# Attention and a routed expert layer on one core: expert biases added on VectorE, norms applied on ScalarE, and new instruction orders on four engines

**Trace summary.** The page is one execution under the profiler, slowest core; times in us unless marked ns, Lnnn a source line. Parts: engine busy times, 40 slices in busy tenths (PEclk is TensorE's granted clock), DMA queues, the critical chain, the costliest instruction groups (busy, mean ns, idle before and its releaser), DMA issues.

```text
span 1104.5 us, 19617 instructions
## 1 busy us (share of the span) xinstructions
PE 862.9 (78%) x7018; PEld 630.3 (57%) x7018; DVE 465.8 (42%) x1429; ACT 445.9 (40%) x782; POOL 347.8 (31%) x380
## 2 busy tenths in 40 slices
PE   2578887777797979788989898789787888888900
PEld 1356665565575757557666666566565555556600
DVE  2545566566544444455444454544334240101011
ACT  2155654464463545435445454453433422222200
POOL 2000144233131313131325252424244535203265
PEclk9989888888897888968898989888787965555555
DMA  2115533502131313122323132223232535333322
GB/s 76 47 32 204 191 118 136 210 23 62 51 105 46 106 35 100 52 69 67 91 70 105 57 105 66 78 65 90 70 106 70 155 109 148 102 95 103 110 76 67
DMA packets 99745, 101.32 MB, mean 92 GB/s; under 512 B 11568, under 2 KB 78144, under 8 KB 99648
## 3 DMA queue, kind: packets, MB, share of 16 engines
q1 hardware_dynamic: 81248, 63.93, 19.9%
q0 software_dynamic: 8192, 16.79, 5.1%
q10 hardware_dynamic: 10208, 19.33, 4.7%
HBM read 55.58 MB, written 44.43 MB: 91 GB/s over the span
## 4 chain that ended last, share of the span: by engine, by line
PE 66%; DVE 16%; ACT 7%; issue 6%; POOL 3%; DMA 1%; SPq 0%; ACTq 0%; POOLq 0%; DVEq 0%
PE ps L1167 7%; PE ps L1156 7%; PE ps L1142 7%; PE ps L1153 6%; PE ps L1070 6%; PE ps L1003 6%; PE ps L989 4%; PE ps L1114 3%; PE ps L1135 3%; PE ps L1124 3%; POOL yg L460 3%; DVE xn L781 2%; PE ps L1118 2%; ACT qexp L542 2%; PE ps L1062 2%
## 5 line engine op out<-in xcount | busy, mean ns | idle before, releaser
L448 POOL DMA_INDIRECT xbin<-xs,idx x128 | 125.1, 977 | 217.7 <-DVE idx L828 183.3
L905 DVE TENSOR_TENSOR yr<-ps,x 128x256 f32<-128x256 f32 x99 | 42.0, 424 | 335.4 <-PE ps L1167 333.8
L460 POOL DMA_INDIRECT yg<-ybin,idy x128 | 125.1, 977 | 143.1 <-DVE part L898 106.9
L601 ACT ACTIVATE hb<-ps,wt 128x256 f32<-128x256 f32 x99 | 46.9, 474 | 199.2 <-PE ps L1156 199.1
L408 POOL TENSOR_TENSOR ve<-mv,eps_s 128x4 f32<-128x4 f32 x32 | 6.4, 201 | 346.7 <-DVE mv L736 346.7
L872 DVE TENSOR_REDUCE smax<-ps 128x8 f32<-128x512 f32 x128 | 87.1, 680 | 65.9 <-PE ps L1070 65.9
L989 PE MATMUL ps<-cst,pr 128*128 128x128 f32 x512 | 90.4, 305 | 21.8 <-ACT prT L520 21.8
L520 ACT ACTIVATE prT<-ps 128x512 f32<-128x512 f32 x128 | 76.4, 597 | 74.1 <-PE ps L989 73.1
L1070 PEld LDWEIGHTS ps<-kexp,qexp 64*128 64x128 f32 x1024 | 97.2, 262 | 3.8
L1070 PE MATMUL ps<-kexp,qexp 64*128 64x128 f32 x1024 | 96.2, 348 | 0.0
L989 PEld LDWEIGHTS ps<-cst,pr 128*128 128x128 f32 x512 | 67.4, 158 | 45.8 <-issue 25.4
(11 more groups left out here) (126 smaller groups left out, 1304.6 us busy)
## 6 DMA issues: line engine op xcount, KB each, us to landing
wt<-in_wcat SPq DMA_DIRECT2D x99, 192.5 KB, 2.4
xbin<-zero ACTq DMA_DIRECT2D x8, 2304.0 KB, 11.7
xr<-xbin SPq DMA_DIRECT2D x99, 128.0 KB, 2.1
ybin<-yr SPq DMA_DIRECT2D x99, 128.0 KB, 1.8
xin<-in_x SPq DMA_DIRECT2D x16, 256.0 KB, 2.7
cT<-in_ctxT SPq DMA_DIRECT2D x16, 256.0 KB, 2.8
part<-in_x SPq DMA_DIRECT2D x16, 256.0 KB, 2.8
out<-part SPq DMA_DIRECT2D x16, 256.0 KB, 2.9
```

The lines of the kernel that those rows point to most:

```text
L448: pool.indirect_dma_start(out=xbin[GROUP_OF[r] % 2], out_offset=bass.IndirectOffsetOnAxis(ap=idx[:, r, k, i:i + 1], axis=0), in_=xs[:, k, ...
L460: pool.indirect_dma_start(out=yg[:, combined.index(c) % 2, k, i, :], out_offset=None, in_=ybin[GROUP_OF[c]], in_offset=bass.IndirectOffset ...
```

**Starting point.**

- time, median of 3 (lowest to highest): 1107.55 us (1107.16 to 1110.38)
- profiled execution: its time, its span: 1106.32 us, 1104.5 us
- mean granted TensorE clock: 0.789 of full speed
- TensorE matmuls, busy: 862.9 us (78%)
- TensorE weight loads (beside the matmuls): 630.3 us (57%)
- VectorE: 465.8 us (42%)
- ScalarE: 445.9 us (40%)
- GpSimd: 347.8 us (31%)
- DMA: 101.32 MB, mean 92 GB/s

**Reference program.**

```python
x = x + tanh(g_xattn) * attention(layernorm(x), ctx, ctx, mask, wq, bk, ...)
# the expert layer, on xt = layernorm(x) as 8192 rows of 128:
scores = softmax(xt @ gate_w.T)
top_vals, idx = top_k(scores, 2)
xs = xt[:, None, :] * top_vals[:, :, None]
for e in range(8):
    mask = (idx == e)
    h  = silu(xs @ w1[e].T + b1[e])
    x2 = h @ w2[e].T + b2[e]
    x3 = xs @ w3[e].T + b3[e]
    y  = y + sum(x2 * x3 * mask, axis=1)
z = silu(xt @ sw1.T) * (xt @ sw2.T) @ sw3.T
x = x + tanh(g_ffn) * (y + z)
```

**Change tried.**

- The biases b3 and b2 are no longer matmuls. They lie, repeated for all 128 partitions, behind each expert's weights (`wcat`, 641 values a row in place of 385), and one VectorE instruction per tile adds both to the 512 columns of x3 and x2 in PSUM (`tile_x3_x2`). The product x3 * x2 moves to GpSimd (`tile_out`), and the copy of x3 by ScalarE goes; the tanh factor is applied when gathered rows are added (`combine`).
- The w3 matmul moves from `tile_up` to `tile_down`, and the tile's transposes share a PSUM bank with the first matmul; x3 and x2 share the other.
- LayerNorm's application, (x - mean) * rstd, moves from VectorE (`tensor_scalar`) to ScalarE (Identity with scale and bias); VectorE computes only the offset -mean * rstd.
- The instruction orders of TensorE, ScalarE, VectorE, GpSimd and of the DMA queue are new: a chunk begins and ends within four steps (c0 to c3 below), a step has six tiles throughout, `pr` has one buffer in place of two, weights have six buffers in place of four. Set-up on VectorE now comes ahead of the first LayerNorm statistics, and scatters and gathers are issued in four parts.

Below is the core of the diff, with the new order of TensorE; the other three orders are left out.

```diff
-WROW = 3 * P + 1
+WROW = 5 * P + 1
...
+SLOTS = 6
...
+            def tile_out(t):
+                pool.wait_ge(v_x32, t + 1)
+                if t >= 3:
+                    pool.wait_ge(*stored(t - 3))
+                pool.tensor_tensor(yr[:, t % 3, :, :], x32[:, t % 2, 0, :, :], x32[:, t % 2, 1, :, :], ALU.mult).then_inc(s_mul, 1)
...
+            def ln1(f):
+                act.wait_ge(v_nm1, f + 1)
+                if f:
+                    act.wait_ge(p_xt, f)
+                for i in range(CT):
+                    last = act.activation(xn1[:, i, :], xin[:, f % 2, i, :], ACT.Identity, bias=nm1[:, i:i + 1],
+                                          scale=rs1[:, i:i + 1])
+                last.then_inc(s_xn1, 1)
+
+            def ln2(d):
+                act.wait_ge(v_nm2, d + 1)
+                if d >= 2:
+                    act.wait_ge(p_x2t, d - 1)
+                    act.wait_ge(s_xs, at(d - 2, 2, 2))
+                for i in range(CT):
+                    last = act.activation(xn2[:, d % 2, i, :], part[:, d % PARTS, i, :], ACT.Identity,
+                                          bias=nm2[:, i:i + 1], scale=rs2[:, i:i + 1])
+                last.then_inc(s_xn2, 1)
...
             def tile_x(t):
                 act.wait_ge(p_tx, t + 1)
-                if t >= 3:
-                    act.wait_ge(p_g, t - 2)
-                act.activation(xc[:, t % 3, :], ps[:, TB, 0:T], ACT.Copy).then_inc(a_xc, 1)
+                if t >= 4:
+                    act.wait_ge(p_x2, t - 3)
+                act.activation(xc[:, t % 4, :], ps[:, TA, 0:T], ACT.Copy).then_inc(a_xc, 1)
 
             def tile_h(t):
                 act.wait_ge(p_g, t + 1)
                 if t >= 2:
                     act.wait_ge(p_x2, t - 1)
-                act.activation(hb[:, t % 2, :], ps[:, TA, 0:T], ACT.Silu, bias=b1(t)).then_inc(a_h, 1)
-                if t >= 2:
-                    act.wait_ge(v_prod, t - 1)
-                act.activation(x3[:, t % 2, :], ps[:, TA, T:2 * T], ACT.Copy, scale=tgf[:, 0:1]).then_inc(a_x3, 1)
...
+            def offset1(f):
...
+                dve.scalar_tensor_tensor(nm1[:, :], mv1[:, :, 0], -1.0, rs1[:, :], ALU.mult, ALU.mult).then_inc(v_nm1, 1)
...
             def combine(c):
-                k = combined.index(c)
                 dve.wait_ge(s_gat[c], 16 * 2 * CT)
                 x1 = part[:, c % PARTS, :, :]
-                link(dve.tensor_tensor(x1, x1, yg[:, k % 2, 0, :, :], ALU.add))
-                dve.tensor_tensor(x1, x1, yg[:, k % 2, 1, :, :], ALU.add).then_inc(v_comb, 1)
-
-            def tile_prod(t):
+                for i in range(2):
+                    last = dve.scalar_tensor_tensor(x1, gathered(c)[:, i, :, :], tgf[:, 0:1], x1, ALU.mult, ALU.add)
+                    if not i:
+                        link(last)
+                last.then_inc(v_comb, 1)
+
+            def tile_x3_x2(t):
                 dve.wait_ge(p_x2, t + 1)
-                dve.wait_ge(a_x3, t + 1)
-                if t >= 3:
-                    dve.wait_ge(*stored(t - 3))
-                dve.tensor_tensor(yr[:, t % 3, :, :].rearrange("p a d -> p (a d)"), ps[:, TB, T:2 * T], x3[:, t % 2, :],
-                                  ALU.mult).then_inc(v_prod, 1)
...
-            def tile_x(t, q):
+            def tile_x(t, up):
+
                 pe.wait_ge(s_xr[t % RING], 16 * (t // RING + 1))
                 if t:
                     pe.wait_ge(a_xc, t)
-                if done(q - 2):
-                    pe.wait_ge(v_prod, done(q - 2))
+                if done(up):
+                    pe.wait_ge(a_h, done(up))
                 for i in range(TP):
-                    last = pe.transpose(ps[:, TB, P * i:P * i + P], xr[:, t % RING, i, :], ident)
+                    last = pe.transpose(ps[:, TA, P * i:P * i + P], xr[:, t % RING, i, :], ident)
                 last.then_inc(p_tx, 1)
 
-            def bias_rows(o, t, k, stop=False):
-
-                g = tile_group(t)
-                j = t - FIRST_TILE[g]
-                pe.matmul(o.rearrange("p (a d) -> p a d", a=TP), which[:, g, j:j + 1].broadcast_to([2 * E, P]),
-                          bc(b32_r[:, k, :], 1, TP), start=True, stop=False)
-
-            def tile_up(t):
-                pe.wait_ge(s_wt[t % RING], 16 * (t // RING + 1))
-                pe.wait_ge(a_xc, t + 1)
+            def tile_up(t, rows):
+
+                pe.wait_ge(s_wt[t % WRING], 16 * (t // WRING + 1))
+                pe.wait_ge(a_xc, done(rows))
                 if t:
-                    pe.wait_ge(a_x3, t)
-                if t == FIRST_TILE[tile_group(t)]:
-                    pe.wait_ge(v_tab, tile_group(t) + 1)
-                    pe.wait_ge(s_ready, 3)
-                pe.matmul(ps[:, TA, 0:T], w1(t), xc[:, t % 3, :], start=True, stop=True)
-                bias_rows(ps[:, TA, T:2 * T], t, 0)
+                    pe.wait_ge(a_h, t)
+                pe.matmul(ps[:, TA, T:2 * T], w1(t), xc[:, t % 4, :], start=True, stop=True).then_inc(p_g, 1)
+
+            def tile_down(t):
+                pe.wait_ge(a_h, t + 1)
+                if t:
+                    pe.wait_ge(v_x32, t)
                 for i in range(TP):
-                    last = pe.matmul(ps[:, TA, T + P * i:T + P * i + P], xc[:, t % 3, P * i:P * i + P], w3(t), start=False,
-                                     stop=(i == TP - 1))
-                last.then_inc(p_g, 1)
-
-            def tile_down(t, q):
-                pe.wait_ge(a_h, t + 1)
-                pe.wait_ge(a_xc, done(q + 1))
-                if t:
-                    pe.wait_ge(v_prod, t)
-                bias_rows(ps[:, TB, T:2 * T], t, 1)
+                    pe.matmul(ps[:, TB, P * i:P * i + P], xc[:, t % 4, P * i:P * i + P], w3(t), start=True, stop=True)
                 for i in range(TP):
                     last = pe.matmul(ps[:, TB, T + P * i:T + P * i + P], hb[:, t % 2, P * i:P * i + P], w2(t),
-                                     start=False, stop=(i == TP - 1))
+                                     start=True, stop=True)
                 last.then_inc(p_x2, 1)
...
+            def step(s):
+                c0, c1, c2, c3, q = s, s - 1, s - 2, s - 3, SLOTS * s
+                if live(c2):
+                    probs_t(c2, 7)
+                if q - 5 in TILE_AT:
+                    tile_x(TILE_AT[q - 5], q - 6)
+                if live(c3):
+                    shared_second(c3, 0)
+                if live(c1):
+                    probs_t(c1, 0)
+                if q - 4 in TILE_AT:
+                    tile_x(TILE_AT[q - 4], q - 6)
+                if q - 6 in TILE_AT:
+                    tile_down(TILE_AT[q - 6])
+                if q - 3 in TILE_AT:
+                    tile_x(TILE_AT[q - 3], q - 6)
+                if live(c3):
+                    rank(c3)
+                    shared_first(c3, 1)
+                if q - 5 in TILE_AT:
+                    tile_up(TILE_AT[q - 5], q - 3)
+                if live(c2):
+                    pv(c2, 1)
+                if q - 4 in TILE_AT:
+                    tile_up(TILE_AT[q - 4], q - 3)
+                if live(c0):
+                    x_t(c0)
+                if live(c3):
+                    shared_second(c3, 1)
+                if q - 2 in TILE_AT:
+                    tile_x(TILE_AT[q - 2], q - 4)
+                if live(c0):
+                    queries(c0)
+                if q - 3 in TILE_AT:
+                    tile_up(TILE_AT[q - 3], q - 2)
+                if q - 5 in TILE_AT:
+                    tile_down(TILE_AT[q - 5])
+                if live(c2):
+                    o_t(c2)
+                if live(c1):
+                    scores(c1, 3)
+                if q - 4 in TILE_AT:
+                    tile_down(TILE_AT[q - 4])
+                if q - 2 in TILE_AT:
+                    tile_up(TILE_AT[q - 2], q - 2)
+                if live(c3):
+                    z(c3)
+                if live(c1):
+                    probs_t(c1, 1)
+                if live(c0):
+                    keys(c0)
+                if live(c2):
+                    attn_out(c2)
+                if q - 1 in TILE_AT:
+                    tile_x(TILE_AT[q - 1], q - 2)
+                if live(c1):
+                    probs_t(c1, 2)
+                if live(c0):
+                    scores(c0, 0)
+                if live(c1):
+                    probs_t(c1, 3)
+                if live(c0):
+                    values(c0)
+                if q - 3 in TILE_AT:
+                    tile_down(TILE_AT[q - 3])
+                if live(c1):
+                    pv(c1, 0)
+                    probs_t(c1, 4)
+                if live(c0):
+                    scores(c0, 1)
                 if q in TILE_AT:
-                    tile_up(TILE_AT[q])
+                    tile_x(TILE_AT[q], q - 2)
+                if live(c2):
+                    x2_t(c2)
+                if q - 2 in TILE_AT:
+                    tile_down(TILE_AT[q - 2])
+                if live(c1):
```

(246 more changed lines are left out.)

522 lines of the change are left out of this document (178 added, 344 removed).

**Effect.** Change in run time: -29.7%.

The kernel after takes 777.05 us (median; 776.48 to 781.21) against 1107.36 us in the same comparison: ratio 0.7032, 95% interval 0.6998 to 0.7066. The span falls from 1104.5 to 779.4 us, TensorE's busy time from 862.9 to 625.0 us, and its mean granted clock rises from 0.789 to 0.922.

A forecast was written before the change was run, and what follows sets the result against it. TensorE was taken to set the time where the change acts, with 66% of the chain of waits. 1107.5 - 77 (bias matmuls) - 11 (norms) + 14 (stalls, set-up) gave 1033 us, 8 times in 10 between 990 and 1075.

The forecast's parts named there:

- The bias matmuls hold 77 us of the chain: On TensorE, removing 198 bias matmuls (91.2 us busy, 7% of the chain of waits) was counted as about 77 us saved.
- The norms on ScalarE bring 11 us: VectorE's LayerNorm application holds 22 us of the chain; ScalarE must do it instead, so half, 11 us, was counted saved.
- The new order loses about 14 us: Back-to-back tile stages sharing a PSUM half wait for evictions, about 10 us over 30 unaccompanied tiles; set-up adds a few.
- The added work on VectorE and GpSimd lies beside the matmuls: Per tile, a 691 ns VectorE addition and some 0.5 us GpSimd product were to lie behind the matmuls with two buffers.
- The rival, steps that become rings of latencies: Single buffers idle TensorE beyond the 5.5 us saved per step; at 7 us over 22 steps, near 1140 us; slower 0.10.

**Why the prediction was wrong.**

The direction was right and the size was not: 1033 us (990 to 1075) was forecast, 777 us measured. What was missed is that the change shortens the work that stays on TensorE, mostly through the granted clock, and takes away the old order's waits.

**The main cause.** The gain of 330 us has two main parts, as runs of kernels in between show. "The middle" is the stretch in which routed tiles run beside attention, "tiles alone" the stretch behind it.

1. *The bias matmuls, by their 16-row form: 140 us.* The kernel before with these matmuls spread over 128 rows (one operand zero in the added rows), their number and columns unchanged, took 967.3 us in place of 1107.4. With tiles alone the granted clock was 0.52 with the 16-row form and 0.94 with the 128-row form, and that stage lasted 170.5 and 107.3 us. The middle fell from 582.2 to 507.9 us while its clock rose only from 0.85 to 0.89; length times clock, an estimate, puts some 43 us of this on a second effect: at full clock too, the matmuls around a 16-row one start later. Without any bias matmul and with the norms on ScalarE the kernel took 966.8 us, so beyond their form their work was worth nothing that these two runs show; what the norms did there was not measured by itself.
2. *The new orders: 175 us.* From the kernel before with 128-row bias matmuls (967.3 us) to the kernel after with 128-row bias matmuls put back (792.6 us) the number of matmuls is the same. Up to the last attention and shared-expert work the time falls from 805.7 to 629.8 us: 115.0 us less idle time of TensorE (177.1 to 62.0) and 60.9 us less busy time for the same count, at a clock of 0.98 in place of 0.89 in the middle. This pair holds the norms on ScalarE too, worth 6.9 to 10.7 us by putting them back, and the product on GpSimd, the new place of the w3 matmul and the buffers, which were not measured by themselves. That the clock follows from the waits was shown by putting one wait per step into the kernel after: 57.1 us of waits took it from 777.05 to 886.6 us, with a clock of 0.90 in place of 0.99 in the middle.

The rest, 15.6 us (792.6 to 777.05), is what the bias matmuls cost as work in the new orders. Where they have 16 rows there, they cost 97.3 us more (889.9 us).

**Point by point.**

- *The bias matmuls hold 77 us of the chain, so 77 us go with them.* The mechanism failed: a share of a chain prices an instruction by its own length and leaves the length of all others as it is. Their work in the 128-row form is 16 us in the new orders; their 16-row form costs 97 us more there and 140 us in the old ones, some 40 of them each time by matmuls that start later and the rest through the clock. The trace of the kernel before had the sign of the second: a stretch with TensorE busy for 76 of 85 us at half the full clock. It was quoted and not priced.
- *The norms on ScalarE bring 11 us.* This agrees with the runs: putting them back cost 10.7 us, and 6.9 us in the kernel that also has the bias matmuls back.
- *The new order loses about 14 us by stages that wait for an eviction, and set-up.* This was the largest miss, since up to the last attention and shared-expert work the orders save 176 us. The prediction looked at the new stalls of the tile path only, and not at the old order's waits, which the trace already listed (43.8 us for the second norm, 31.2 for the shifted scores, 24.8 for the routing rows). The clock fell behind them: between 525 and 530 us TensorE was busy for 3.30 of 5 us, and in the next 5 us, busy throughout, it ran at 0.50. With tiles alone the sign was right: from the old orders to the new, both with 128-row bias matmuls, that stage grew from 107.3 to 133.8 us, 26.5 in place of 10. In the kernel after, TensorE waits there 25.4 us for tile rows from HBM and 13.7 for VectorE to empty the PSUM bank of x3 and x2. The end gives it back: 52.5 to 27.2 us.
- *The added work on VectorE and GpSimd lies beside the matmuls.* Right in the middle, where TensorE waits 1.6 us in all for the addition. It took 687 ns a tile (691 forecast), the product on GpSimd 753 (some 500).
- *The rival, steps that become rings of latencies.* It did not come about: TensorE is busy for 379.9 of 401.5 us in the middle of the kernel after.
- *All of TensorE's other work takes as long as before.* This was not said but assumed, and it is the step that failed. Up to the last attention and shared-expert work TensorE's busy time fell from 711.9 to 548.6 us, with a clock of 0.99 in place of 0.85 in the middle; the removed matmuls had been busy for only 91.2 us in the whole kernel.

The Trainium skill, "TensorE: Matmul & The Clock Gate", section "What's actually happening", says that the clock is gated by how busy TensorE has been recently. The run with one wait per step agrees (1.00, then 0.50 behind the wait). The tile stage before does not, if busy is read as having a matmul in flight: 150.5 of 170.5 us busy at 0.52. The measurement decides.

**What to carry to other kernels.**

Read the granted clock by stage before pricing a change by the chain: where TensorE is busy at 0.50, or the clock falls behind a wait in each step, the lever is what lowers the clock, and it moves the length of every other matmul. Fill waits of TensorE by ordering independent work into them; here a wait cost about twice its length. Where matmuls over few rows (here biases over 16) stand between matmuls over 128, try them over 128 rows with zeros in one operand: in the kernel before this alone was worth 13% (967.3 against 1108.7 us beside it).

**What the runs showed of the hardware.**

That matmuls over few rows go with a low granted clock, and with longer tiles at full clock, was not in the prediction. In the tile stage of the kernel before, at a granted clock of 0.50, one tile looks like this (TensorE's instructions in order of time: start, us, what, and the idle time ahead):

```profile
964.93 0.66 PE L1135 MATMUL ps<-cst,xr 128*128 128x128 f32 x2 [0.61 <-DVE yr L905]
965.38 1.06 PE L1153 MATMUL ps<-xc,wt 128*128 128x256 f32 x2
966.37 0.58 PE L1142 MATMUL ps<-b_r,which 16*128 16x256 f32 x1
966.88 1.22 PE L1156 MATMUL ps<-wt,xc 128*128 128x128 f32 x4
968.03 0.58 PE L1142 MATMUL ps<-b_r,which 16*128 16x256 f32 x1
968.54 1.22 PE L1167 MATMUL ps<-wt,hb 128*128 128x128 f32 x4
```

in its middle, at 1.00, like this:

```profile
595.43 0.60 PE L1153 MATMUL ps<-xc,wt 128*128 128x256 f32 x2
595.96 0.38 PE L1142 MATMUL ps<-b_r,which 16*128 16x256 f32 x1
596.26 0.71 PE L1156 MATMUL ps<-wt,xc 128*128 128x128 f32 x4
596.91 0.38 PE L1142 MATMUL ps<-b_r,which 16*128 16x256 f32 x1
597.22 0.71 PE L1167 MATMUL ps<-wt,hb 128*128 128x128 f32 x4
```

and with 128-row bias matmuls, in the tile stage and at 1.00, like this:

```profile
872.53 0.44 PE L1135 MATMUL ps<-cst,xr 128*128 128x128 f32 x2 [1.03 <-DMA xr<-xbin]
872.80 0.60 PE L1153 MATMUL ps<-xc,wt 128*128 128x256 f32 x2
873.05 0.47 PE L1142 MATMUL ps<-b_r,which 128*128 128x256 f32 x1
873.35 0.61 PE L1156 MATMUL ps<-wt,xc 128*128 128x128 f32 x4
873.71 0.36 PE L1142 MATMUL ps<-b_r,which 128*128 128x256 f32 x1
873.91 0.61 PE L1167 MATMUL ps<-wt,hb 128*128 128x128 f32 x4
```

From the start of the w1 matmuls (L1153) to that of the w2 matmuls (L1167) pass 3.16, 1.79 and 1.11 us. The first two differ by the clock (1.2 and 2.4 GHz), the last two by the form: at the same clock four w3 matmuls (L1156) hold up what follows for 0.65 us in place of 0.36, and the w1 matmuls for 0.53 in place of 0.25. The first tile has the shorter idle time ahead of it (0.61 us against 1.03) and yet the lower clock. Beside attention the 16-row form hardly lowers the clock in the new orders (0.97 against 0.98) and costs 45.9 us all the same. Why the chip does either no run here shows, and other matmuls with fewer than 128 rows (the scores use 64) were not tried in another form.
